# x of blocks 4 to 7 loaded transposed and normalised there; products on 64 rows placed next to each other

### Which function is being tuned?

```python
xn = (x - mean(x)) / sqrt(var(x) + eps)
q, k, v = silu(xn @ Wq), silu(xn @ Wk), silu(xn @ Wv)
# per head, per chunk of 128 tokens:
o  = ((q @ k.T) * mask) @ v + lam_q * (q @ kv)
kv = lam_c * kv + (k * lam_k).T @ v
o = layernorm(o) * gamma + beta
s = (o * sigmoid(xn @ Wg1 @ Wg2)) @ Wo
g = silu(xn @ W.T + b + xn @ (up_aux @ lora_up @ lora_down @ down_aux).T)
y = x + s * g
```

### What does the change do?

Three things. Low-rank factors that stood on rows 64 to 95 and 96 to 127 are laid out on rows 0 to 63 and 64 to 127 (zeros beside them), and T1 and D4 become one tile TD. In `block_steps` and in the last block, `qkv` and the gate products are moved so that in most blocks they follow the score products directly, with no unit of 128 rows between; the order of F and K in blocks 2 to 4 is swapped, and other steps shift with them. For tiles 8 to 15 the steps `xn` and `xt` are gone: mean and root of each token go to a tensor in memory, come back spread over all partitions (`sb`, 256 KB for a block), x is loaded transposed a further time (`n`, 8 loads of 512 KB), GpSimd subtracts the mean in place (`xc`) and VectorE scales it into XNT (`xb`).

```diff
@@ -77,41 +77,60 @@
 def block_steps(b, fill):
     g, h, t = 2 * b, 2 * b + 1, 2 * b + 4
     n = len(fill)
     at = {i: [] for i in range(-1, n)}
     at[-1] += [("t1", b + 1), ("s", g, 0)]
     if b <= 2:
-        at[0] += [("nt", g - 1)]
-    at[0] += [("s", g, 1), ("kt", g)]
-    if b <= 2:
+        at[0] += [("nt", g - 1), ("s", g, 1)] + [("qkv", g)] * (b == 1) + [("kt", g)]
         at[1] += [("y", g - 1)]
-        at[2] += [("qkv", g), ("sv", g), ("kvm", g), ("ost", g), ("kvd", g + 1)]
         at[3] += [("gd", b, 0)]
         at[4] += [("gd", b, 1)]
+        if b == 1:
+            at[3] += [("xst", t), ("xst", t + 1)]
+            at[4] += [("xn", t), ("xn", t + 1)]
     else:
-        at[1] += [("gd", b, 0)]
-        at[2] += [("qkv", g), ("sv", g), ("kvm", g), ("ost", g), ("kvd", g + 1), ("gd", b, 1)]
+        at[-1] += [("gd", b, 0)]
+        at[0] += [("s", g, 1), ("qkv", g), ("gd", b, 1), ("kt", g)]
+    at[2] += [("qkv", g)] * (b == 2) + [("sv", g), ("kvm", g), ("ost", g), ("kvd", g + 1)]
     at[5] += [("no", g)]
-    at[7] += [("nt", g), ("s", h, 0)]
-    at[8] += [("s", h, 1), ("kt", h), ("y", g)]
-    at[9] += [("qkv", h), ("sv", h), ("kvm", h), ("ost", h), ("kvd", h + 1)]
-    if b <= 2:
-        at[3] += [("xst", t), ("xst", t + 1)]
-        at[4] += [("xn", t), ("xn", t + 1)]
-    if t < NTILE:
+    at[6 if n > 12 else 7] += [("nt", g)]
+    at[7] += [("s", h, 0)]
+    if n > 12:
+        at[8] += [("y", g)]
+    if n == 20:
+        at[9] += [("s", h, 1), ("qkv", h)]
+        at[10] += [("kt", h)]
+        at[11] += [("sv", h), ("kvm", h), ("ost", h), ("kvd", h + 1)]
+        at[14] += [("no", h)]
+        at[16] += [("nt", h)]
+        at[18] += [("y", h)]
+    elif n == 16:
+        at[8] += [("s", h, 1), ("qkv", h), ("kt", h)]
+        at[9] += [("sv", h), ("kvm", h), ("ost", h), ("kvd", h + 1)]
+        at[11] += [("no", h)]
+        at[12] += [("nt", h)]
+        at[14] += [("y", h)]
+    else:
+        at[8] += [("s", h, 1), ("kt", h), ("y", g)]
+        at[9] += [("qkv", h), ("sv", h), ("kvm", h), ("ost", h), ("kvd", h + 1)]
+        at[11] += [("no", h)]
+    if b == 1:
         at[6] += [("xt", t)]
-        at[9 if b <= 2 else 8] += [("xt", t + 1)]
-    if b >= 2 and t + 2 < NTILE:
-        at[n - 2] += [("xst", t + 2), ("xst", t + 3)]
-        at[n - 1] += [("xn", t + 2), ("xn", t + 3)]
-    if b == 1:
-        at[n - 1] += [("no", h)]
-    else:
-        at[n - 6 if n == 20 else 11] += [("no", h)]
-        at[n - 4] += [("nt", h)]
-        at[n - 2] += [("y", h)]
+        at[9] += [("xt", t + 1)]
+    if 4 <= b + 2 < NB:
+        c0, c1, m0, m1 = (8, 10, 12, 14) if n == 16 else (8, 12, 12, 17)
+        at[c0] += [("xc", b + 2, 0)]
+        at[c1] += [("xc", b + 2, 1)]
+        at[m0] += [("xb", b + 2, 0)]
+        at[m1] += [("xb", b + 2, 1)]
+    if b + 3 < NB:
+        at[n - 8 if n > 12 else 6] += [("xst", t + 2)]
+        at[n - 7 if n > 12 else 7] += [("xst", t + 3)]
+        at[n - 2] += [("sb", b + 3)]
     at[n - 1] += [("qh", g + 2), ("qh", h + 2)]
...
     for b in range(2, NB - 3):
-        s += block_steps(b, four("Q", b + 1) + four("O", b - 1) + four("K", b + 1) + four("F", b + 1)
+        s += block_steps(b, four("Q", b + 1) + four("O", b - 1) + four("F", b + 1) + four("K", b + 1)
                          + four("V", b + 1))
     for b in range(NB - 3, NB - 1):
         s += block_steps(b, four("Q", b + 1) + four("O", b - 1) + four("K", b + 1) + four("V", b + 1))
     b = NB - 1
     g, h = 2 * b, 2 * b + 1
-    s += [("s", g, 0), ("F", b - 1, 0), ("s", g, 1), ("kt", g), ("F", b - 1, 1),
-          ("gd", b, 0), ("qkv", g), ("sv", g), ("kvm", g), ("ost", g), ("F", b - 1, 2), ("gd", b, 1),
-          ("s", h, 0), ("F", b - 1, 3), ("s", h, 1), ("O", b - 1, 0), ("no", g), ("O", b - 1, 1),
+    s += [("s", g, 0), ("F", b - 1, 0), ("s", g, 1), ("qkv", g), ("kt", g), ("F", b - 1, 1),
+          ("sv", g), ("ost", g), ("gd", b, 0), ("s", h, 0), ("F", b - 1, 2), ("F", b - 1, 3),
+          ("s", h, 1), ("gd", b, 1), ("kvm", g), ("O", b - 1, 0), ("no", g), ("O", b - 1, 1),
           ("qkv", h), ("sv", h), ("ost", h), ("O", b - 1, 2), ("nt", g), ("O", b - 1, 3), ("F", b, 0),
           ("y", g), ("no", h), ("F", b, 1), ("F", b, 2), ("nt", h), ("F", b, 3), ("y", h),
           ("OL", 0, 0), ("OL", 0, 1), ("OL", 1, 0), ("OL", 1, 1)]
...
+    dstat = nc.dram_tensor("stat", [T, 2], F32, kind="Internal").ap()
...
-    T1 = [mk(f"T1{i}", [128, 256], BF16) for i in range(2)]
-    D4 = [mk(f"D4{i}", [128, 256], BF16) for i in range(2)]
+    TD = [mk(f"TD{i}", [128, 512], BF16) for i in range(2)]
     U4 = mk("U4", [128, 1024], BF16)
...
+    ST = [mk(f"ST{i}", [128, 512], F32, at=off[f"XN{i}"]) for i in range(2)]
...
     LOADS = [("x", t) for t in range(8)]
     for b in range(NB):
+        if 4 <= b + 3 < NB:
+            LOADS += [("n", b + 3, 0), ("n", b + 3, 1)]
         LOADS += [("r", b, 0), ("r", b, 1)]
-        if 2 * b + 9 < NTILE:
+        if b + 4 < NB:
             LOADS += [("x", 2 * b + 8), ("x", 2 * b + 9)]
     RPOS = {e: n for n, e in enumerate(LOADS)}
...
+    def normalised(b):
+        return (s_xte, 2 * b + 2) if b < 4 else (s_xb, 2 * (b - 3))
+    def last_sum(b):
+        return s_u, max(SUM[u] for u in SUM if u[0] in "QKVF" and u[1] == b or u[:1] == ("st",) and u[2] == b)
...
                 if old[0] == "x":
-                    sp.wait_ge(s_xn, old[1] + 1)
+                    sp.wait_ge(s_xn if old[1] < 8 else s_xmv, old[1] + 1)
+                elif old[0] == "n":
+                    sp.wait_ge(s_xb, 2 * (old[1] - 4) + old[2] + 1)
                 elif old[0] == "r":
...
+                    if t < 10:
+                        dve.wait_ge(s_xn, t - 1)
+                    else:
+                        dve.wait_ge(s_st[t % 2], 16 * ((t - 8) // 2))
                 mean_var(src[:, 0:512], src[:, 512:1024], BSX[t % 2], MVX[t % 2]).then_inc(s_xmv, 1)
...
+            elif kind == "xb":
+                b, h = st[1], st[2]
+                dve.wait_ge(s_xc, 2 * (b - 4) + h + 1)
+                dve.wait_ge(*last_sum(b - 3))
+                dve.tensor_tensor(out=A(XNT[b % 3], 0, h * 1024, [[256, 4], [1, 256]]),
+                                  in0=A(slot(("n", b, h)), 0, 0, [[256, 4], [1, 256]]),
+                                  in1=A(ST[b % 2], 0, 1, [[0, 4], [2, 256]]),
+                                  op=ALU.mult).then_inc(s_xb, 1)
...
             elif kind == "lu":
                 act.wait_ge(*summed(st))
-                act.activation(out=U4[64:128, st[1] * 512:(st[1] + 1) * 512],
-                               in_=bank(st)[64:128, :], func=AF.Copy).then_inc(s_ua, 1)
+                act.activation(out=U4[:, st[1] * 512:(st[1] + 1) * 512],
+                               in_=bank(st)[:], func=AF.Copy).then_inc(s_ua, 1)
             elif kind == "t1":
                 b = st[1]
                 act.wait_ge(*summed(st))
-                act.activation(out=D4[b % 2][64:128, :], in_=bank(st)[64:128, 0:256], func=AF.Copy)
+                act.activation(out=TD[b % 2][:, 0:256], in_=bank(st)[:, 0:256], func=AF.Copy)
                 for r in range(2):
-                    ins = act.activation(out=T1[b % 2][64 * r:64 * r + 64, :],
-                                         in_=bank(st)[0:64, 0:256], func=AF.Copy)
+                    ins = act.activation(out=TD[b % 2][64 - 64 * r:128 - 64 * r, 256:512],
+                                         in_=bank(st)[64 * r:64 * r + 64, 0:256], func=AF.Copy)
                 ins.then_inc(s_ua, 1)
...
                 for r, out in ((0, bank0), (1, bank1)):
                     oc = 2 * (u + r) + j
                     mm = pe.matmul(out[:, j * 256:(j + 1) * 256],
-                                   U4[64 + 32 * r:96 + 32 * r, oc * 128:(oc + 1) * 128],
-                                   D4[b % 2][64 + 32 * r:96 + 32 * r, :],
+                                   U4[64 * r:64 * r + 64, oc * 128:(oc + 1) * 128],
+                                   TD[b % 2][64 * r:64 * r + 64, 256 - 256 * r:512 - 256 * r],
                                    start=(j == 0 and not last), stop=(j == 1 and last),
-                                   tile_position=(64 + 32 * r, 0))
+                                   tile_position=(64 * r, 0))
...
                 h = st[1]
                 pe.wait_ge(*bank_free(st))
-                pe.matmul(bank(st)[64:128, :], UAUXB[:, E:E + 64], UAUXB[:, h * 512:(h + 1) * 512],
-                          start=True, stop=True, tile_position=(0, 64)).then_inc(s_u, 1)
+                pe.matmul(bank(st)[:], UAUXB[:, E:E + 128], UAUXB[:, h * 512:(h + 1) * 512],
+                          start=True, stop=True).then_inc(s_u, 1)
...
-                pool.tensor_tensor(out=RSX[t % 2][:], in0=VEX[t % 2][:], in1=EXPO[:],
+                pool.tensor_tensor(out=MVX[t % 2][:, 1:2], in0=VEX[t % 2][:], in1=EXPO[:],
                                    op=ALU.pow).then_inc(s_xrs, 1)
+                if t >= 8:
```

(58 more changed lines are left out.)

### What does the profiler show before the change?

How to read it: one execution, slowest core, us unless ns; L and a number is a source line. 1 busy time by engine, 2 the same in 40 slices (tenths; PEclk the granted TensorE clock), 3 DMA queues, 4 the chain that set the end, 5 groups by cost and what they waited for, 6 DMA issues and landing times.

```text
span 383.6 us, 10720 instructions; the slowest of 8 cores (381.8 to 383.6 us)
## 1 busy us (share of the span) xinstructions
PE 367.5 (96%) x4082; PEld 286.0 (75%) x4082; DVE 161.9 (42%) x226; ACT 190.4 (50%) x383; POOL 145.5 (38%) x191
## 2 busy tenths in 40 slices
PE   6789999999998999999999999999999999998995
PEld 6578786666757887885888768886788578857885
DVE  2600004025467548733448053651447144525534
ACT  1215444643665474547444655537445743464470
POOL 3736134262448245380072503452051606251512
PEclk9999999999999999999999999999999999999998
DMA  7999998999204411611215030420304101100113
GB/s 172 189 166 168 148 205 152 169 236 210 101 2 134 148 54 54 223 56 31 81 57 167 0 111 2 141 84 0 111 25 143 56 2 57 57 0 2 58 55 112
DMA packets 16513, 37.77 MB, mean 98 GB/s; under 512 B 2874, under 2 KB 5050, under 8 KB 16464
## 3 DMA queue, kind: packets, MB, share of 16 engines
q1 hardware_dynamic: 9312, 26.01, 21.3%
q0 software_dynamic: 7152, 11.08, 19.1%
HBM read 39.77 MB, written 8.39 MB: 126 GB/s over the span
## 4 chain that ended last, share of the span: by engine, by line
PE 74%; DMA 13%; issue 4%; POOL 4%; DVE 3%; ACT 1%; DVEq 0%; POOLq 0%; ACTq 0%
PE pr L806 41%; PE pr L817 11%; DMA WF<-wt 7%; PE pr L669 5%; DMA WQ<-wq 3%; PE ps L847 3%; PE po L875 2%; DMA WK<-wk 2%; PE pr L889 1%; PE pr L830 1%; PE po L863 1%; PE pr L766 1%; POOL RING L969 1%; PE pr L678 1%; PE pr L777 1%
## 5 line engine op out<-in xcount | busy, mean ns | idle before, releaser
L932 POOL TENSOR_SCALAR VEO<-MVO 128x1 f32<-128x1 f32 x16 | 4.4, 277 | 151.1 <-DVE MVO L458 151.1
L497 DVE TENSOR_TENSOR SAB<-ps,MASKT 128x1024 bf16<-128x1024 f32 x32 | 39.2, 1224 | 45.9 <-PE ps L847 45.8
L658 ACT ACTIVATE UN<-pr,HALF 128x128 bf16<-128x128 bf16 x128 | 46.6, 476 | 16.1 <-PE pr L669 16.1
L806 PE MATMUL pr<-YT,WO 128*128 128x256 bf16 x448 | 51.9, 273 | 0.6 <-DVE SG L538 0.6
L817 PE MATMUL pr<-WV,XNT 128*128 128x512 bf16 x224 | 51.2, 379 | 0.0
L806 PEld LDWEIGHTS pr<-YT,WO 128*128 128x128 bf16 x448 | 43.0, 98 | 6.8 <-issue 1.9
L806 PE MATMUL pr<-XNT,WQ 128*128 128x256 bf16 x384 | 45.8, 273 | 0.0
L806 PE MATMUL pr<-XNT,WK 128*128 128x256 bf16 x384 | 45.0, 273 | 0.0
L806 PE MATMUL pr<-XNT,WF 128*128 128x256 bf16 x384 | 44.7, 273 | 0.0
L526 DVE SCALAR_TENSOR_TENSOR YT<-TH,UN 128x1024 bf16<-128x1024 f32 (+1 forms) x17 | 20.4, 1201 | 56.7 <-ACT UN L658 56.7
L806 PEld LDWEIGHTS pr<-XNT,WQ 128*128 128x128 bf16 x384 | 36.2, 98 | 7.0 <-issue 1.9
(11 more groups left out here) (111 smaller groups left out, 521.9 us busy)
## 6 DMA issues: line engine op xcount, KB each, us to landing
RING<-x SPq DMA_DIRECT2D x16, 512.0 KB, 7.6
RING<-xt SPq DMA_DIRECT2D x16, 512.0 KB, 4.6
y<-RING SPq DMA_DIRECT2D x14, 512.0 KB, 3.6
WQ<-wq POOLq DMA_DIRECT2D x8, 256.0 KB, 8.8
WK<-wk POOLq DMA_DIRECT2D x8, 256.0 KB, 9.0
WF<-wt POOLq DMA_DIRECT2D x8, 256.0 KB, 14.4
WV<-wv POOLq DMA_DIRECT2D x8, 256.0 KB, 10.9
WO<-wo POOLq DMA_DIRECT2D x8, 256.0 KB, 13.8
```

The source lines that it names most:

```text
L497: dve.tensor_tensor(out=SAB[:, w * 1024:(w + 1) * 1024], in0=PS[:], in1=MASKT[:, w * 1024:(w + 1) * 1024], op=ALU.mult).then_inc(s_mk, 1)
L658: ins = act.activation(out=UN[:, f * 128:(f + 1) * 128], in_=bank16(st)[:, f * 128:(f + 1) * 128], func=AF.Identity, bias=HALF[:, 8 + f:9 ...
L806: mm = pe.matmul(bank(st)[:, j * 256:(j + 1) * 256], WS[w][:, k * 1024 + oc * 128:k * 1024 + (oc + 1) * 128], src[:, k * 256:(k + 1) * 256 ...
```

### What were the times without the change?

| | before |
|---|---|
| time, median of 3 runs | 386.59 us (385.24 to 408.29) |
| profiled execution: time | 385.14 us |
| profiled execution: span of the slowest core | 383.6 us |
| PE (TensorE matmul) busy | 367.5 us, 96% |
| DVE (VectorE) busy | 161.9 us, 42% |
| ACT (ScalarE) busy | 190.4 us, 50% |
| POOL (GpSimd) busy | 145.5 us, 38% |
| DMA moved | 37.77 MB, mean 98 GB/s |

### What happened to the run time?

The kernel now needs 6.7% more time.

The changed kernel takes 412.01 us (median of 4 runs, 410.43 to 428.72) against 385.91 us for the kernel before: a ratio of 1.067, 95% interval 1.061 to 1.074. It is 26 us slower, where 380.2 was forecast. (The ratio leaves out two disturbed runs, of 408.29 and 428.72 us.) The profiled execution took 412.34 us, its slowest core a span of 410.8 us.

What follows compares the result with a forecast made beforehand. The prediction took TensorE to bound the kernel: 3.5 us of transposes plus 3.2 of excursions less 1 of new waits, about 5.7 us off 385.2 and 386.6, gave 380.2 us, likely between 375.5 and 386.0.

Steps and rivals of the forecast that it cites:

- TensorE sets the time: Whole kernel: TensorE, busy 367.5 of 383.6 us, bounds it; only what leaves its stream or newly makes it wait counts.
- Eight transposes of x gone: TensorE's stream: the transposes of eight x tiles leave it, 0.44 us each, saving 3.5 us.
- Sixteen excursions: Blocks 1 to 6 and the last: 16 switches to 64-row products go, about 0.2 us each, saving 3.2 us.
- About 1 us of new waits, since these steps are placed several units ahead: Added subtractions on GpSimd, scalings on VectorE and loads: placed several units ahead, they cost about 1 us of new waits.
- The strongest way to the other side: In four blocks a late GpSimd subtraction holds VectorE and TensorE, some 4 us each, about 396 us; over 2% slower: 0.07.
- the 5.7 us that were forecast: Whole kernel: the net gain forecast, 3.5 + 3.2 - 1, about 5.7 us off the shorter runs.

### Why was the prediction wrong?

The main cause of the 26 us: the change put a wait for a memory round trip into GpSimd's stream ahead of the scaling of q by the decays, which TensorE needs at the head of the next block. At the heads of blocks 3 to 5 GpSimd stood still 7.5 to 10.6 us for two stores of 1 KB (mean and root of the tokens) to land, and TensorE waited 23.8 us in all for the scaled q. With the read-back of these stores moved behind the two scalings, and nothing else changed, the kernel took 387.26 us instead of 412.01. The kernel before took 385.91.

Point by point:

- TensorE sets the time, so only what leaves its stream or makes it wait counts. Right: TensorE's busy time hardly moved (367.5 to 368.9 us), its waits did.
- Eight transposes of x gone, 0.44 us each, 3.5 us. Right, as a saving: with the order of the products as before and the read-back moved, a core's span less TensorE's waits fell from 372.6 to 369.2 us, 3.4 us for all of the change but the new order of the products. The transposes were not measured alone.
- Sixteen excursions (runs of products on 64 rows between products on 128) gone, 0.2 us each, 3.2 us. Right in sum, but by luck in its two factors: the new order on top of that brought it to 366.0 us, 3.2 less, while the matmuls in order of time show 74 excursions with the old order and 51 with the new, the same on all eight cores. So 23 went, and each gave about 0.14 us. A score group takes 0.33 us before a unit of 128 rows and 0.23 us before another product on 64 rows. The Trainium skill's page "TensorEngine Tiling (Array Packing)", section "Tiling Modes", says that changing the tiling mode drains TensorE; the 0.10 us between the two agree with a cost of the change, and no run here shows that it is a drain.
- "About 1 us of new waits, since these steps are placed several units ahead": the step that failed. The waits grew by 25.7 us in the changed kernel (from 11.5 to 37.2 us on the slowest cores), and still by 5.7 with the read-back moved (from 10.0 to 15.7, medians of the cores). I looked at how far ahead the added steps stood of their own readers. What mattered was what stood behind them in the same stream. The read-back has its reader, the subtraction, half a block away; the step right behind it, the scaling of q, has its reader within a unit, since the change had moved that reader, the state product, forward. With the product back in its old place, and the read-back still ahead, the kernel took 398.42 us, and TensorE's waits for the scaled q were 12.6 instead of 23.8 us: the lost slack made it twice as bad.
- The strongest way to the other side was named as a late subtraction on GpSimd which holds VectorE, at 396 us. One list, in-order streams and GpSimd were right, but subtraction and path were not: with the subtraction cut to one element per partition the kernel took 418.47 us. The load on GpSimd was not the cause, a wait on it was.
- Not in the sum at all: the clock. After a stop TensorE ran part of the next stretch at the half level (granted clock 0.77 and 0.78 around the second of the three long waits, and, with the read-back moved, a unit of 3.08 instead of 1.92 us behind a wait of 2.54 us). In the changed kernel this about used up what the shorter stream saved: on the slowest core the span grew by 410.8 - 383.6 = 27.2 us and the waits by 25.7, so that span less waits was 1.5 us longer, not 6.6 shorter, a difference of 8.1. The trace accounts for it: behind the three long waits and one of 2.5 us TensorE was busy for 15.6 us at a granted clock of 0.50, which by estimate loses half of that, 7.8 us.
- The gain that the kernel with the read-back moved did not show was taken back by other waits, the largest new one 2.5 us for the last scaling of x, which stood on VectorE behind a product that waits for ScalarE. With it moved one unit earlier in that kernel, ahead of that product, the kernel took 382.73 us where the kernel before took 385.53, a ratio of 0.9925 (0.9898 to 0.9952): about half of the 5.7 us that were forecast.

What stays open is what sets the landing of the small stores: from issue to landing the longest took 10.65 us in the changed kernel, 12.20 with the read-back moved and 17.41 with the subtraction cut, for the same bytes (slowest core of each). The DMA packets in the trace part this in two. In the three long stops of the changed kernel the store's last packet ended 2.7, 4.5 and 6.0 us after the issue, with the subtraction cut 8.9 to 13.0 us; the landing came 4.6 to 4.9 us behind that packet in the changed kernel, in the second stop with nothing else moving on the core. The Trainium skill's page "DMA: Bandwidth & Descriptors", section "Anatomy of one DMA — SWDGE (gpsimd) path", puts the fixed cost of such a transfer at about 2.0 us, most of it the confirmation that the last byte has landed, and quotes that it can be surprisingly long when the target is HBM. The runs show the long delay and not the 2.0 us: the shortest of the three took 7.55 us for 1 KB, 4.9 us of it behind its last packet.

### What carries over to other kernels?

Before a step that waits for a transfer goes into an engine's in-order stream, look at what stands behind it: the wait costs what the first urgent step behind it loses, however far off the transfer's own reader is. Issue what is ready first, and put the wait as late as its own reader allows. Where a change also moves a reader forward, check again the slack of what it reads: here the forward move alone did no such harm (387.26 us with the read-back moved), and together with the early wait it doubled that wait's cost.

### What did the runs show of the hardware that was not expected?

- A store of 1 KB from GpSimd's queue took 7.55, 9.39 and 10.65 us from issue to landing in one execution, 4.6 to 4.9 us of each after its last packet had ended.
- A VectorE scaling of 128x1024 took 3.13 us where it ran beside GpSimd's scaling of q and 1.22 us elsewhere in the same execution; GpSimd's own two scalings then took 5.17 us together instead of 4.33. Both engines lost time where they worked at the same time.
- With the read-back moved TensorE stood still for 1.4 to 2.7 us on each core for nothing that the profile shows (on the core of the longest span 2.19 us, in the middle of a unit of O), against 0.8 us at most before; in the changed kernel it was 0.3 to 2.8 us. Each of the ten such gaps over 0.5 us with the read-back moved ends 0.3 to 4.9 us after a transfer of 16 KB began on the queue that the profile calls instruction. That points at the loading of instructions; no run shows that it is the cause.
